# Two layers of attention and experts on one core: VectorE's small chained operations put one by one between longer ones

## What was changed

The chains become generators with a `yield` between their operations, and two places take one piece at a time.

In the search, step a's small work is collected in `a0_steps`, and one piece is put in front of each of the 14 search operations. What stood behind the search of step a (combine, top-2, choice, ranks) is now put between the operations of the search of step a + 1; what stood in front of it stays in its step. The addition to x comes behind these.

In the last pairs, the end of the ranks of S3 is spread over the accumulations from pair 29 on: one piece behind the reciprocal and one behind the first of the two sums. Elsewhere the old functions run the generators to their end at once.

```
+        def a0_steps(e, a):
+            b, r = a // 8, a % 8
+            if b > 0 and r == 3:
+                yield from a0_nrm_steps(e, b - 1, 1)
...
+            if a - 1 in COMBINE_A0:
+                t = COMBINE_A0[a - 1]
+                yield from combine_steps(e, S0, range(t, t + 1))
+            if a - 1 in TOP_A0:
+                yield from top2_steps(e, S1.parts[TOP_A0[a - 1]])
+            if a - 1 in CHOICE_A0:
+                yield from choice_steps(e, S1.parts[CHOICE_A0[a - 1]])
+            if a - 1 in RANK_A0:
+                yield from place_part_steps(e, S1.parts[RANK_A0[a - 1]])
+            elif a - 2 in RANK_A0 and RANK_A0[a - 2] == 2:
+                yield from place_end_steps(e, S1)
+
+            if 2 <= b <= 6 and r == 0:
+                dve_a0_x(e, b - 2)
+                yield
...
+            if a in NORM_A0:
+                yield from stats_steps(e, S1.parts[NORM_A0[a]])
+                yield
+            if 0 < b < B - 1 and r == 0:
+                yield from a0_norm_steps(e, b + 1)
+
         def dve_a0(e):
             for a in range(8 * B):
...
+                beside = a0_steps(e, a)
                 if a >= LEAD:
-                    dve_a0_topk(e, a)
...
+                    for i in range(TK):
+                        next(beside, None)
+                        dve_a0_topk(e, a, i, i + 1)
+                for _ in beside:
+                    pass
```

```
-        def dve_a1_acc(e, g, u):
+        def dve_a1_acc(e, g, u, beside=None):
...
             e.reciprocal(rden1[:, n % 2 * 2:n % 2 * 2 + 2], bank[n % 2][:, D:2 * W1:W1]).then_inc(C["den"], 1)
+            if beside:
+                next(beside, None)
...
+                if beside and j == 0:
+                    next(beside, None)
...
-            elif p - 1 in RANK_A1 and RANK_A1[p - 1] == 2:
-                dve_place_end(e, S3)
             if p >= 0:
-                dve_a1_acc(e, p, 2)
-                dve_a1_acc(e, p, 3)
+                dve_a1_acc(e, p, 2, ends if p >= LAST_RANK else None)
+                dve_a1_acc(e, p, 3, ends if p >= LAST_RANK else None)
```

More of the change, by code:

```diff
@@ L1419, in dve_stats @@
             e.tensor_scalar(mv_[:, 0:2 * CT:2], mv_[:, 0:2 * CT:2], -1.0, None, ALU.mult).then_inc(R["mv"], 1)
+        def dve_stats(e, m):
+            for _ in stats_steps(e, m):
+                pass
         def dve_xn(e, m):
@@ L1449, in dve_top2, with choice_steps @@
             i.then_inc(R["top"], 1)
-        def dve_choice(e, m):
+        def dve_top2(e, m):
+            for _ in top2_steps(e, m):
+                pass
+        def choice_steps(e, m):
             q1 = m.q + 1
@@ L1480, in dve_choice @@
                 e.tensor_tensor(m.of(w, 1, 1), m.of(w), m.of(th), ALU.mult).then_inc(R["pw"], 1)
+        def dve_choice(e, m):
+            for _ in choice_steps(e, m):
+                pass
         def dve_comb(e, u):
@@ L1637, in dve_combine @@
                                        op0=ALU.mult, op1=ALU.add).then_inc(M["x"], 1)
+        def dve_combine(e, g, ts):
+            for _ in combine_steps(e, g, ts):
+                pass
         def dve_setup(e):
@@ L1725, in dve_a0_norm @@
             i.then_inc(A["mv"], 1)
+        def dve_a0_norm(e, b):
+            for _ in a0_norm_steps(e, b):
+                pass
         def dve_a0_topk(e, a, i0=0, i1=TK):
@@ L1751, in dve_a0_nrm @@
                             rden[:, :].unsqueeze(2).to_broadcast([P, H0, DH0]), ALU.mult).then_inc(A["nrm"], 1)
+        def dve_a0_nrm(e, b, g):
+            for _ in a0_nrm_steps(e, b, g):
+                pass
         def dve_a0_x(e, b):
@@ L1782, in build @@
         COMBINE_A0 = {5 + 2 * t: t for t in range(GT)}
+        def a0_steps(e, a):
+            b, r = a // 8, a % 8
+            if b > 0 and r == 3:
+                yield from a0_nrm_steps(e, b - 1, 1)
+            if b > 0 and r == 1:
+                yield from a0_nrm_steps(e, b - 1, 0)
+            if a == 8 * B - 1:
+                yield from a0_nrm_steps(e, b, 0)
+            if a - 1 in COMBINE_A0:
[11 more added lines that the diff above has]
+                dve_a0_x(e, b - 2)
+                yield
+            elif b >= 6 and r == 7:
+                dve_a0_x(e, b - 1)
+                yield
+            if a in NORM_A0:
+                yield from stats_steps(e, S1.parts[NORM_A0[a]])
+                yield
+            if 0 < b < B - 1 and r == 0:
+                yield from a0_norm_steps(e, b + 1)
@@ L1798, in dve_a0 @@
-                if a == 8 * B - 1:
-                    dve_a0_nrm(e, b, 0)
-                if 0 < b < B - 1 and r == 0:
-                    dve_a0_norm(e, b + 1)
-                if a >= LEAD:
-                    dve_a0_topk(e, a)
-                if a in COMBINE_A0:
-                    t = COMBINE_A0[a]
-                    dve_combine(e, S0, range(t, t + 1))
-                if a in TOP_A0:
-                    dve_top2(e, S1.parts[TOP_A0[a]])
-                if a in CHOICE_A0:
-                    dve_choice(e, S1.parts[CHOICE_A0[a]])
@@ L1929, in dve_a1_step @@
             if p >= 0:
-                dve_a1_acc(e, p, 0)
-                dve_a1_acc(e, p, 1)
+                dve_a1_acc(e, p, 0, ends if mapped else None)
+                dve_a1_acc(e, p, 1, ends if mapped else None)
             if at_step(p, 4):
@@ L2050, in vector_program @@
             dve_blocks(e, S2, dve_beside_s2)
+            ends = place_end_steps(e, S3)
             for p in range(-1, PAIRS):
-                dve_a1_step(e, p)
+                dve_a1_step(e, p, ends)
+            for _ in ends:
+                pass
             dve_blocks(e, S3, dve_beside_s3)
```

68 lines of the change are left out of this document (44 added, 24 removed).

## What the kernel has to compute

```
x = x + 0.5 * experts0(layernorm(x))      # 8 experts, top 2, gated linear units, 256 hidden
x = x + sparse_attention(layernorm(x))    # 8 heads of 16
x = x + 0.5 * experts0(layernorm(x))
x = x + 0.5 * experts1(layernorm(x))      # 8 experts, top 2, relu
x = x + cross_attention(layernorm(x))     # 16 heads of 64, 256 fixed sources
x = x + 0.5 * experts1(layernorm(x))
```

```
thr    = top_k(scores, 25)[..., 24:25]
probs  = softmax(where(scores >= thr, scores, -inf))
```

## The kernel as it stood

| | us |
|---|---|
| three runs | 1057.31, 1058.24, 1060.13 |
| median | 1058.24 |
| profiled execution, its time | 1057.54 |
| its span, first to last instruction | 1055.7 |

### Its profile

How to read it: one execution, slowest core, us unless ns; L and a number is a source line. 1 busy time by engine, 2 the same in 40 slices (tenths; PEclk the granted TensorE clock), 3 DMA queues, 4 the chain that set the end, 5 groups by cost and what they waited for, 6 DMA issues and landing times.

```text
span 1055.7 us, 18269 instructions
## 1 busy us (share of the span) xinstructions
PE 952.6 (90%) x5092; PEld 729.0 (69%) x5092; DVE 788.8 (75%) x3092; ACT 576.3 (55%) x1313; POOL 460.1 (44%) x538
## 2 busy tenths in 40 slices
PE   5989988987889898967999899999999999997994
PEld 3668866766677776846996667875666666666863
DVE  5865899999999999995556944446878786866234
ACT  3447654544444554523765454877766767652541
POOL 2630079887668767844004643002702040033034
PEclk9999965555555555555999899999999999999998
DMA  9876422000600000023775313741100000005952
GB/s 308 309 230 195 131 66 105 14 13 11 101 2 13 8 1 9 14 75 93 208 215 158 91 38 110 216 121 31 41 2 1 1 21 1 1 22 158 260 158 73
DMA packets 63444, 95.66 MB, mean 91 GB/s; under 512 B 12128, under 2 KB 41968, under 8 KB 63216
## 3 DMA queue, kind: packets, MB, share of 16 engines
q1 hardware_dynamic: 46256, 71.94, 23.2%
q0 software_dynamic: 6144, 12.60, 4.1%
q10 hardware_dynamic: 10944, 9.97, 2.8%
HBM read 69.94 MB, written 30.83 MB: 95 GB/s over the span
## 4 chain that ended last, share of the span: by engine, by line
PE 45%; DVE 27%; issue 4%; ACT 3%; POOL 3%; DMA 1%; SPq 0%; POOLq 0%; ACTq 0%; DVEq 0%
DVE vb L1739 10%; PE bank L796 10%; DVE sg L1741 9%; PE bank L407 6%; PE bank L781 5%; PE bank L420 4%; PE bank L364 3%; PE bank L771 3%; PE bank L376 2%; PE bank L765 2%; PE bank L552 2%; PE bank L395 1%; POOL yg L2097 1%; PE bank L538 1%; PE bank L757 1%
## 5 line engine op out<-in xcount | busy, mean ns | idle before, releaser
L2097 POOL DMA_INDIRECT yg<-ys,posg x96 | 95.4, 994 | 139.8 <-issue 69.7
L1764 POOL TENSOR_SCALAR vb<-sS,vb 128x256 f32<-128x256 f32 x126 | 115.7, 930 | 67.8 <-DVE vb L1739 63.3
L1739 DVE MAX8 vb<-sg 128x8 f32<-128x256 f32 x384 | 142.5, 411 | 0.0
L2081 POOL DMA_INDIRECT xsc<-xnS,posu x96 | 97.3, 1014 | 65.1 <-DVE posu L1510 37.8
L1139 ACT ACTIVATE hb<-sS,negm 128x256 f32<-128x256 f32 x128 | 58.0, 501 | 114.5 <-POOL negm L2113 113.3
L552 PEld LDWEIGHTS bank<-kn,qn 128*128 128x128 f32 x512 | 111.8, 320 | 1.5 <-ACT qn L1145 1.5
L407 PE MATMUL bank<-xbT,ws 128*128 128x256 f32 x456 | 112.3, 383 | 0.1
L552 PE MATMUL bank<-kn,qn 128*128 128x17 f32 x512 | 106.1, 348 | 1.0 <-ACT qn L1145 1.0
L1741 DVE MATCH_REPLACE8 sg<-vb,sg 128x256 f32<-128x256 f32 x256 | 102.5, 406 | 0.0
L364 PE MATMUL bank<-xnT,ws 128*128 128x512 f32 x192 | 96.7, 631 | 0.8 <-ACT xnT L953 0.8
L1770 POOL TENSOR_TENSOR hb<-vb,hb 128x512 f32<-128x512 f32 x63 | 79.9, 1269 | 31.5 <-ACT hb L1139 24.5
(11 more groups left out here) (225 smaller groups left out, 1914.7 us busy)
## 6 DMA issues: line engine op xcount, KB each, us to landing
ws<-tab_m SPq DMA_DIRECT2D x46, 450.0 KB, 3.8
ws<-tab_m SPq DMA_DIRECT2D x54, 321.0 KB, 3.5
xb<-xsc SPq DMA_DIRECT2D x76, 128.0 KB, 3.1
ys<-ysb ACTq DMA_DIRECT2D x76, 128.0 KB, 3.4
xsc<-qn SPq DMA_DIRECT2D x3, 2048.0 KB, 16.1
pk<-packed SPq DMA_DIRECT2D x1, 3209.0 KB, 10.9
tab_m<-packed SPq DMA_DIRECT2D x5, 512.0 KB, 11.7
ws<-packed SPq DMA_DIRECT2D x8, 256.0 KB, 4.5
```

The source lines that it names most:

```text
L1739: e.max(m8s[:, m:m + 8], s).then_inc(A["tk"], 1)
L1764: i = e.tensor_scalar(msk[:, n * S:n * S + S], sS[:, s:s + S], m[:, n, TOPK - 1:TOPK], None, ALU.is_ge)
L2081: e.indirect_dma_start(xsc[:, :], at(posu[g.p], t, k), xnS[:, g.tile(t)], None).then_inc(s_sc, 16)
L2097: e.indirect_dma_start(yg[:, y:y + D], None, ys[:, :], at(posg[g.p], g.order[t], k)).then_inc(s_g[t % GY], 16)
```

## On the chip

Faster: a run takes 0.91% less time than it did.

| | before | changed |
|---|---|---|
| median | 1058.88 us (4 runs, 1057.31 to 1060.13) | 1048.74 us (4 runs, 1048.32 to 1049.29) |
| profiled execution | 1057.54 us | 1048.32 us |
| its span | 1055.7 us | 1046.5 us |
| VectorE busy | 788.8 us | 778.8 us |

The ratio is 0.9909, 95% interval 0.9895 to 0.9922: 0.9% faster, 10.1 us by these medians. Forecast were 4.6 us and 1053.6; the gain is 2.2 times that, and the measured time lies 0.3 us under the low end of the range.

What follows compares the result with a forecast made beforehand. VectorE was taken to set the pace. From 1058.24 us, the search was to save 4.6 (8.2 from links, less 3.9 for meetings, plus 0.3 for inner waits) and the last pairs 0: 1053.6 us, range 1049.0 to 1058.0.

Steps and rivals of the forecast that it cites:

- Sign and place: Whole kernel: faster, with 4.6 us gained in the search from step 11 on and 0 in the last pairs.
- the tail pays out: Rival, last blocks: if SyncE does not decide their start, up to 3.5 us more gain, 1050.1 us; chance 0.05.
- Only step 11 and later count: Search: VectorE waits 1.18 us for TensorE at step 11's reciprocal, a moment that stays, so earlier gains are waited away.
- the wait of the earlier trace rows would grow: Sign at step 11's reciprocal: time at 182.2 unmoved, VectorE's wait there longer than 1.18 us.
- The links: Search from step 11: 68 waits between chained small VectorE operations go, 0.12 us each, 8.2 us gained.
- the inner waits: Search: waits inside the old groups of small operations also go, some 0.3 us gained.
- The meetings: Search: small VectorE operations beginning during GpSimd's multiply stand still; 7.8 us new for 3.9 old, 3.9 given back.
- The rival of missed meetings: Search steps 33, 49, 59: CASTs slip in front of GpSimd's multiply, 3.3 us not given back, 1050.3 us; chance 0.27.
- TensorE as the bound: Rival, search: half-clock TensorE, busy about 41 of 44.5 us a block, takes most of the gain; 1057.8 us, chance 0.16.
- The slower case: Rival, search: links bring nothing (under 0.057 us each decides) while new stops beside GpSimd's multiply cost 3.9 us; 1062.1, chance 0.07.
- The last pairs: Ranks' end spread from pair 29: last pair some 4.5 us sooner, but only rmap's time counts, so 0 gained.
- one cost called hidden: S3's first block: its first 3 us may run at half clock, 1.5 us of work, mostly hidden by SyncE's pace.

Runs made afterwards that it cites:

- e1: Experiment 1: changed kernel with the end of S3's ranks in one piece again, in pair 30; 1047.63 us, ratio 0.991 to the kernel before.
- e2: Experiment 2: kernel before with only the end of S3's ranks spread over the last accumulations, search untouched; 1058.82 us, ratio 1.0014.
- e3: Experiment 3: changed kernel with all pieces of a step in front of its 14 search operations, so new order without interleaving; 1059.02 us, ratio 1.0017.
- e7: Changed kernel plus a sum over 8 numbers, one SBUF operand, before the seventh search operation of steps 12 to 63; 1051.78 us, ratio 0.9945.
- e9: Changed kernel with SyncE issuing the first four blocks' rows of S3 after two weight loads instead of four; 1048.46 us, ratio 0.9913.
- e11: Changed kernel with two ranks pieces per place in the last accumulations and search pieces kept clear of GpSimd's multiply in steps 40, 49, 55, 58, 60; 1046.14 us.
- e5: Changed kernel plus a 128x2 addition, both operands in SBUF, before the seventh search operation of steps 12 to 63; 1066.48 us, ratio 1.0089.
- e6: Changed kernel plus a 128x2 addition, both operands in SBUF, before the second search operation of steps 12 to 63; 1058.66 us, ratio 0.9994.
- e4: Changed kernel with two pieces of the ranks' end at each place in the last accumulations instead of one; 1046.47 us, ratio 0.990.
- e10: Same as e11, plus SyncE issuing S3's first rows after two weight loads instead of four; 1047.87 us, ratio 0.9908.

## Review

### Why the prediction was right, and where it was too small

**Sign and place: right.** The measured time is nearer to the rivals at 1050.1 (the tail pays out) and 1050.3 (the three CASTs slip in front of the multiply) than to the forecast. The tail paid nothing; of the three CASTs two slipped. The search gave the time and the last pairs none (experiments 1, 2), through the interleaving alone (3).

**Only step 11 and later count: right.** VectorE's time line of step 11, after:
```profile
181.49 0.21 DVE L1804 RECIPROCAL rden<-bank 128x8 f32<-128x8 f32 x1 [1.51 <-PE bank L552]
```
The release moved by 0.69, of which 0.67 had been there since S0: it lies 111.0 to 111.2 us behind S0's first block in every trace, of either search. What VectorE won before it is not in the time. That the wait of the earlier trace rows would grow was no reliable sign. It grew from 1.18 to 1.51 here, but in the second trace of the changed kernel it is 1.12:
```profile
181.25 0.21 DVE L1804 RECIPROCAL rden<-bank 128x8 f32<-128x8 f32 x1 [1.12 <-PE bank L552]
```
There a multiply ahead of step 11 stops a combine for longer, which uses up what had been won (VectorE, then GpSimd):
```profile
152.12 1.42 DVE L1682 SCALAR_TENSOR_TENSOR x<-yg,pw,x 128x128 f32<-128x128 f32 x1
```
```profile
152.12 1.27 POOL L1831 TENSOR_TENSOR hb<-vb,hb 128x512 f32<-128x512 f32 x1
```
The five traces with such a stop at 152 us have waits of 1.11 to 1.13; the six others of the interleaved search have 1.50 to 1.53, with a combine stopped between 162 and 164 us instead and for 0.4 us less (1.00 at 162.35 in the first trace).

**The links: right in kind, small in size.** 68 links at 0.12 us gave 8.2, and 8.5 with the inner waits. Measured: 9.22 us from step 11 on, and 1.0 for the meetings, so 10.2, or 0.15 a link. This is what is left over after the meetings; it isn't added up link by link. (The count itself was one or two short: 12 normalisations were counted, the traces have 13 in steps 11 to 61 and one more in step 63.) By kind, the sum of the starts' distances to the next instruction, before and after (steps 11 to 61): 13 reciprocals 2.95 and 1.39, 18 operations of combines 7.56 and 5.58 (with a meeting in each, 1.0 and 0.7), posf's 3 reduces 0.76 and 0.38. So a reciprocal's link and posf's brought the 0.12 to 0.13 foreseen, and a combine's 0.19. The rest beyond 0.12 fits what e7 shows, but isn't proven by it: an operation between two search operations costs 0.06 us, where I left it at 0.08 to 0.15.

**The meetings: the step that failed, in size.** Foreseen were 7.8 us of new ones for 3.9 old. VectorE's time line of the changed kernel, three of them:
```profile
341.69 0.98 DVE L1420 TENSOR_SCALAR rstdM<-mvM 128x4 f32<-128x4 f32 x1
...
392.61 0.91 DVE L1533 CAST posu<-posf 128x8 uint32<-128x8 f32 x1
...
455.53 0.96 DVE L1558 TENSOR_TENSOR cum<-base,nb 128x8 f32<-128x8 f32 x1
```
GpSimd's multiplies beside them:
```profile
341.37 1.27 POOL L1831 TENSOR_TENSOR hb<-vb,hb 128x512 f32<-128x512 f32 x1
...
392.22 1.27 POOL L1831 TENSOR_TENSOR hb<-vb,hb 128x512 f32<-128x512 f32 x1
...
455.21 1.26 POOL L1831 TENSOR_TENSOR hb<-vb,hb 128x512 f32<-128x512 f32 x1
```
These three end within 0.03 us after the multiply, the combine of step 12 0.15 after. Six came where they were foreseen: steps 12 (187.34, 1.02 us), 40, 49, 55, 58 and 60. Beyond their usual durations they cost 4.9 us. The two others, the CASTs of steps 33 and 59, slipped in front. So 1.0 us is given back instead of 3.9. The forecast's margin at step 33 was 0.04 us to the wrong side, and the trace has it 0.04 us to the right side; in all five traces of this search it is 0.03 to 0.07. The rival of missed meetings came true for two of its three CASTs, 2.2 us by its price; the six others cost 0.7 us less than their 5.6. These 2.9 us and 1.7 of the links make the 4.6 that the search gave beyond the forecast. Step 49's CAST can fall either way with the same program: it was stopped at 392.61 above, but in e9, where GpSimd's multiply begins at 393.35, it slips in front too:
```profile
393.29 0.18 DVE L1533 CAST posu<-posf 128x8 uint32<-128x8 f32 x1
```
e9's search is the shortest of the five, 294.54 us.

**TensorE as the bound: not here, but close.** In the changed kernel VectorE waits only 0.7 us in all from 200 us on. With one delay of 0.94 us on top TensorE took over in e11 for four steps. The rival named the right engine and came about a microsecond too early.

**The slower case: refuted.** It needed links that bring under 0.057 us; they brought 0.15. The Trainium skill, VectorE: DVE Perf Modes, The DRAIN you can't avoid, says that the next operation doesn't start until the pipeline is empty, but its paragraph goes on that a next operation that is not held starts earlier, which my prediction passed over. So it doesn't give 1062.1, and the rows agree with that addition: MAX8s of 0.41 us start 0.33 apart. The rule for authors that I quoted, to cut the number of operations and not the waits, is not borne out here: e3 and the changed kernel have the same operations, and differ by ratios of 1.0017 and 0.9909 to the kernel before. e5 shows where the danger lay: had most pieces begun within the multiply, the change could have lost.

**The last pairs: right, with one cost called hidden that wasn't.** rmap is ready 10.17 us sooner than in the earlier trace rows, so 0.1 us later by itself once the gain at pair 29 is taken off; SyncE's first load is at 948.25, 10.19 sooner than in the earlier trace rows. TensorE's time line, after:
```profile
948.76 2.02 PE L796 MATMUL bank<-VO,sS 128*128 128x129 f32 x16 [0.40 <-DVE zacc L1948]
956.41 0.66 PE L395 MATMUL bank<-pk,xb 128*128 128x128 f32 x2 [5.63 <-issue]
```
The 3.87 us of the earlier trace rows became 5.63 us of idle time, 5 foreseen. The window behind it, columns as in the earlier trace rows:
```profile
955.00:960.00 5.00, 3.03 (x9) 2.22 (x10) 0.00 (x0) 0.77 (x2) 0.00 (x0) 0.53 0.67 191
```
TensorE's granted clock is 0.53, half speed for nearly all of it. Before, the half-clock stretch lay in the last pair; now it lies in S3's first blocks. From the first to the sixth block it takes 9.56 us instead of 7.52, and from there to the last 29.8 instead of 30.7; together 39.4 instead of 38.2. I had put that as hidden behind SyncE; by these two traces 1.2 us of it wasn't, and 10.2 us of gain at S3's first block are 9.0 at its last. How much of it is the clock's stays open. S3 of e1 ran at full clock (row below, columns as above) and took 39.2 us too, with a first part of 7.55 us like before but 31.6 behind it.
```profile
958.71:997.90 39.19, 36.28 (x249) 32.92 (x250) 13.67 (x66) 22.17 (x59) 2.48 (x4) 1.00 0.82 238
```

### What to carry to other kernels

Where one engine sets the pace and its queue has chains of small operations, put each member between independent long operations that are there anyway: a chained operation cost 0.25 us from start to start here, an interleaved one 0.06 to 0.13. Then look at where the pieces land in time: GpSimd's multiply turned six of them into 0.9 to 1.2 us each, and 0.04 us decided on which side one fell. A stop removed in front of another engine's transfers is worth what that transfer's own way allows and no more: trace the next starter (here rmap, then SyncE's loads, then the scatters) before counting the idle time as gain.

### What the runs showed of the hardware

- An addition on VectorE of 128x2 numbers with both operands in SBUF that begins 0.127 us or more after the start of GpSimd's 128x512 multiply ends 0.015 to 0.019 us after the multiply does (23 of 23, e5); one that begins 0.009 to 0.016 after isn't stopped (18 of 18). A larger one ends later: the combine (128x128) 0.15 us after the multiply, the 128x152 product of the earlier trace rows 0.17.
- 0.127 us is no safe distance for others. Stopped as well were a combine that begins 0.07 after the multiply's start, a CAST 0.04 to 0.05 after (e6), a scalar operation 0.03 after (448.59 in the kernel before) and, ahead of step 11, combines that begin 0.003 before to 0.002 after (five traces; one is the row at 152.12). A sum over one operand was stopped in none of 22 that began 0.13 or more after (e7).
- GpSimd's mask of 0.93 us stops the addition of e6 in part: 20 that begin 0.15 to 0.21 us after the mask's start are stopped, 19 of them to 0.48 or 0.49 after it; the 28 that begin under 0.09 or over 0.34 after it are not.
- TensorE's granted clock was half from 955.27 to 962.10 in the changed kernel, after 5.63 us of idle time in front of S3; before, after 3.87 us of idle time, from 960.12 to 963.53. The idle time alone doesn't set the length: in e1, after the same 3.87 us, it was half from 950.28 to 957.11. From S1's last block to S2's first it took 107.6 us in the changed kernel, run again, and 110.4 in e9, which has the same program there: more than e9 was to bring, so a profiled span alone can't rank the last four kernels.
- In e4 and e11 the rows went out 3.9 and 4.1 us after the last scatter was issued, with four weight loads issued in the 3.4 us before it; in e10 2.4 us after, with two loads, the last issued 2.3 us before it. That the loads' transfers hold up the scatter's landing fits this, but no run was made for it. (In the changed kernel, e1 and e2 the rows go out some 6 us after the last scatter, 2.8 us after the fourth load: there SyncE's own pace is enough to explain them.)
- Left open: whether e11 with step 40's normalisation ahead of its other pieces gets back the 1.9 us of step 45.
